# A recommender tower on one core: zero matmuls ahead of some transposes, and chunk 6's layer pieces moved

## The diff under test

It adds a helper that multiplies zeros with zeros and adds the result to `zp`, so values stay as they are. Four such matmuls stand behind each of the z sums 0 and 1 in chunks 1 to 6, three and two ahead of the last two transposes. For the end, the layer pieces of chunk 6 and the first layer's dense part of chunk 7 are placed anew between the transposes, and ScalarE's copy for step 3 of chunk 7 is moved ahead of two activations.

```diff
+            def fill(n):
+
+                for _ in range(n):
+                    nc.tensor.matmul(zp[:, 0:2, :], zeros[:, 0:P], zeros[:, 0:2 * P].rearrange("p (q b) -> p q b", q=2),
+                                     start=False, stop=False, skip_group_check=True)
+
...
             for t in range(1, T - 1):
                 for g in range(G if t < T - 2 else GA):
                     z_sum(t, g)
+                    if g < 2:
+                        fill(4)
                     window(*ORDER[AT_STEP[t, g] + 2])
                     if g == 0:
                         layer1(t - 1, 0)
...
             layer2(t - 1, 0)
             window(t, 2)
             z_sum(t, 1)
+            dense1(t)
+            fill(3)
+            window(t, 3)
             layer2(t - 1, 1)
-            dense1(t)
-            window(t, 3)
             z_sum(t, 2)
+            layer3(t - 1)
+            fill(2)
             window(t, 4)
-            layer3(t - 1)
             z_sum(t, 3)
             z_sum(t, 4)
             last_layer1()
...
             take_window(t, 1)
             relu1(t - 1, 1)
             take_window(t, 2)
+            take_window(t, 3)
             relu2(t - 1, 0)
             relu2(t - 1, 1)
-            take_window(t, 3)
             take_window(t, 4)
             copy_z(t)
```

## What the kernel has to compute

```python
def _L0_rec_ref(xl, x0, w, alpha, hv):          # B, S, F, D, K = 1024, 16, 39, 16, 16
    A = jnp.repeat(x0, s, axis=1)
    Bm = jnp.repeat(xl, f, axis=2).reshape(b, s * f, d)
    return jnp.einsum('bnh,bnd,nk,khd,kd->bkh', A, Bm, alpha, w, hv[..., 0])

e = jnp.stack([tbl_0[ids[:, 0]], ..., tbl_15[ids[:, 15]]], axis=1)
z = _L0_rec_ref(e, r_x0, L0_rec_w, L0_rec_alpha, L0_rec_hv).reshape(1024, -1)
h = jnp.concatenate([z, dense_ctx], axis=1)
h = jnp.maximum(h @ W_top1 + b_top1, 0.0)       # 272 -> 512
h = jnp.maximum(h @ W_top2 + b_top2, 0.0)       # 512 -> 256
y = h @ W_top3                                  # 256 -> 1
```

## Baseline

| what | value |
|---|---|
| time, median of 3 runs | 207.34 us (205.2 to 208.44) |
| the profiled execution's own time | 205.88 us |
| its span in the profile | 204.0 us |
| granted TensorE clock, mean | 1.000 |
| TensorE matmuls | 107.1 us busy (52% of the span) |
| VectorE | 83.8 us (41%) |
| ScalarE | 37.7 us (18%) |
| GpSimd | 76.6 us (38%) |

### Its profile

The page is one execution under the profiler, slowest core; times in us unless marked ns, Lnnn a source line. Parts: engine busy times, 40 slices in busy tenths (PEclk is TensorE's granted clock), DMA queues, the critical chain, the costliest instruction groups (busy, mean ns, idle before and its releaser), DMA issues.

```text
span 204.0 us, 3165 instructions
## 1 busy us (share of the span) xinstructions
PE 107.1 (52%) x1311; PEld 83.0 (41%) x1311; DVE 83.8 (41%) x117; ACT 37.7 (18%) x114; POOL 76.6 (38%) x85
## 2 busy tenths in 40 slices
PE   6940240002111011110111479999999999999995
PEld 1830220002000000000000356778787888788764
DVE  4680010011000000000000578999899999882552
ACT  2300400000010100000000223463433323224311
POOL 4777777777777777777720000000000000000000
PEclk9999999999999999999999999999999999999999
DMA  5999996001000000001000008886868582000000
GB/s 131 343 398 391 244 398 250 6 8 10 6 6 6 6 6 7 7 7 7 6 3 0 0 0 304 276 337 220 321 225 326 162 320 101 3 3 0 3 0 1
DMA packets 7885, 24.74 MB, mean 121 GB/s; under 512 B 2512, under 2 KB 4992, under 8 KB 5824
## 3 DMA queue, kind: packets, MB, share of 16 engines
q1 hardware_dynamic: 4896, 23.35, 32.5%
q0 software_dynamic: 2560, 0.66, 3.3%
q10 hardware_dynamic: 416, 0.54, 0.8%
HBM read 24.54 MB, written 0.00 MB: 120 GB/s over the span
## 4 chain that ended last, share of the span: by engine, by line
PE 44%; issue 43%; another core or an unknown queue 5%; DVE 3%; ACT 2%; DMA 2%; ACTq 0%; DVEq 0%
PE zp L345 9%; PE hp L408 7%; PE hp L382 7%; PE hp L327 5%; PE win L339 5%; PE lk L317 5%; PE hp L377 2%; DVE x_sb L614 2%; DMA x_sb<-in_tab_small 2%; PE hp L445 1%; PE zp L301 1%; ACT tab L692 1%; ACT distance L697 1%; PE hp L301 1%
## 5 line engine op out<-in xcount | busy, mean ns | idle before, releaser
L281 POOL DMA_INDIRECT e_sb<-in_tbl,ids_sb x80 | 76.2, 952 | 26.3 <-issue 24.1
L614 DVE TENSOR_TENSOR x_sb<-x_rep,win 128x1024 f32<-128x1024 f32 (+1 forms) x41 | 47.9, 1190 | 75.4 <-remote 65.7
L327 PE MATMUL hp<-wbd,alpha_sb 128*64 128x128 f32 x80 | 13.3, 385 | 38.7 <-issue 38.7
L327 PEld LDWEIGHTS hp<-wbd,alpha_sb 128*64 128x64 f32 x80 | 8.5, 198 | 41.5 <-issue 41.4
L345 PE MATMUL zp<-x_sb,coef 128*32 128x128 f32 x600 | 24.5, 279 | 0.5 <-DVE x_sb L614 0.5
L339 PE MATMUL win<-ident,e_both 128*128 128x128 f32 x40 | 13.4, 335 | 21.6 <-issue 19.7
L588 DVE SCALAR_TENSOR_TENSOR chosen<-apart_sq,lk 128x416 f32<-128x416 f32 (+1 forms) x16 | 9.6, 602 | 23.0 <-remote 20.9
L339 PEld LDWEIGHTS win<-ident,e_both 128*128 128x128 f32 x40 | 5.7, 142 | 31.0 <-issue 27.2
L382 PE MATMUL hp<-z_sb,w_sb 128*128 128x128 f32 x128 | 16.9, 277 | 0.0
L729 ACT COPY e_both<-e_sb 128x128 f32<-128x128 f32 x40 | 10.9, 296 | 30.3 <-DVE e_sb L599 21.2
L408 PE MATMUL hp<-h_sb,w_sb 128*128 128x128 f32 x120 | 16.4, 279 | 0.1
(11 more groups left out here) (45 smaller groups left out, 66.0 us busy)
## 6 DMA issues: line engine op xcount, KB each, us to landing
x_rep<-in_r_x_a SPq DMA_DIRECT2D x8, 1536.0 KB
x_rep<-in_r_x_b SPq DMA_DIRECT2D x8, 1024.0 KB
e_sb<-in_tbl,ids_sb POOLq DMA_INDIRECT x80
alpha_sb<-in_alpha SPq DMA_DIRECT2D x1, 768.0 KB
w_sb<-in_w_top_z SPq DMA_DIRECT2D x1, 512.0 KB
w_sb<-in_w_top SPq DMA_DIRECT2D x1, 512.0 KB
x_sb<-in_tab_small ACTq DMA_DIRECT2D x1, 432.0 KB
alpha_sb<-in_alpha SPq DMA_DIRECT2D x1, 192.0 KB
```

Of the source, the lines that this page charges most:

```text
L281: pool.indirect_dma_start(e_sb[:, t, f * D:(f + 1) * D], None, tables[f], bass.IndirectOffsetOnAxis(ids_sb[:, t, f:f + 1], 0))\
L327: last = nc.tensor.matmul(coef_bank(g)[W * h:W * (h + 1)], alpha3_sb[:, n // 2 * 2, g, n % 2, :], wbd[:, n % 2].rearrange("p (c h) k -> p ...
L614: nc.vector.tensor_tensor(x_sb[:, k % G, pairs.start:pairs.stop, :], x_rep[:, t % XS, g, pairs.start:pairs.stop, :], win[k % 3][:, 0, :].u ...
```

## Expected

TensorE's in-order queue was taken as the bound: 207.3 us plus 5.4 for the loop's fills plus 0.3 for the end gave 213.0 us, 8 times in 10 between 210.3 and 215.2.

## Timing with the edit

The kernel now needs 2.1% more time.

The changed kernel takes 212.62 us (median of 10 runs) against 207.48 us for the kernel before, 5.1 us more. The ratio is 1.0212 with a 95% interval of 1.0151 to 1.0273: slower, clear of noise, but on which side of 2% is open. This ratio leaves out the slower state of each kernel, the executions more than 1.5% above its fastest; the others average 211.3 against 206.9 us, 4.4 us apart.

A forecast was written before the change was run, and what follows sets the result against it.

The forecast's parts named there:

- TensorE is the bound between 137 and 192 us: Chunk loop: TensorE busy all 14.00 us of a 14 us stretch, so work queued in chunks 1 to 6 moves everything behind.
- A fill matmul costs 0.113 to 0.131 us: Chunks 1 to 6: price of one 256-column zero matmul, from look-ups at 0.44 and 0.51 ns a column.
- The upper price: Added matmuls: 0.131 us each, from nine look-ups of 1,344 columns taking 0.69 us, 0.51 ns a column.
- The 0.15 us of the transpose: Behind z sums: a fill in between may hide 0.15 us, 12 times 1.8 us back; held less likely, left out.
- The sum for the loop: Chunks 1 to 6: 48 fill matmuls cost 5.4 to 6.3 us, nearly all on the path; 5.4 entered the total.
- The end loses 0.3 us: Tail: last products, ending at 196.43 us before, end at about 196.7, about 0.3 us lost.
- The moves: Tail: transpose for step 3 of chunk 7 begins about 1.0 us earlier, the last transpose about 0.8 us later.
- the dealing out: Tail's new order: gains one wait and makes another, with layer 2's second half, activations and last copy before the last transpose.

## Review

### Why the predicted time was right, and which steps were not

In what follows the loop is the stretch from chunk 1's first z sum to chunk 7's, the end is the stretch from there to the last layer 1, a fill is one of the added matmuls on zeros, and a place is a z sum of the loop with four of them behind it.

The main cause: 48 matmuls on zeros were put into TensorE's queue in a stretch in which TensorE is the bound, and each place with four of them lengthens it by a net 0.39 us, twelve places by 4.7 us. The loop takes 61.6 us without them (61.58 and 61.57 in two kernels that have none there) and 66.3 with them (66.28 in the changed kernel, 66.26 with nothing but these fills added). The end adds 0.24 us. Together that is 4.9 us, against 5.1 between the medians and 3.1 to 5.7 by the interval of the ratio. The profiled loop of the kernel before was 62.0 us long, since it began chunk 1 earliest of the kernels with no fills in the loop (127.2 us) and then waited for VectorE's products, 0.34 us.

**TensorE is the bound between 137 and 192 us: right.** It is busy without a gap before and after. As many columns of zeros put into the first 25 us, where TensorE has waits, left the time at 1.004 of before (0.998 to 1.010), though they took 6.8 us. With the fills behind the transposes instead of ahead of them the loop grew by 5.2 us, so it is not the late windows of VectorE that cost.

**A fill matmul costs 0.113 to 0.131 us: a little too much.** One fill at each place takes 0.22 us, four take 0.54, so each further one costs 0.107 us, and 48 would be 5.1 us. The price had been taken from look-ups of 128 to 160 columns each, where a column takes 0.44 to 0.51 ns; here it takes 0.42. The upper price was a misreading: the look-up of 0.69 us stands behind the first layer's dense part, whose matmuls use 16 rows of the array, and its first load starts together with its matmul. The same 1,344 columns behind a layer matmul take 0.58 us in the kernel before (chain, chunk 3), 0.43 ns a column:

```profile
153.26 0.58 PE lk L317 x9
```

The 0.11 us between the two is no price of columns: it goes with where the first load starts, as behind a z sum in the next step. In the Trainium skill, TensorE: Matmul & The Clock Gate, under Back-to-back issue gap, a table gives 262 cycles for 256 columns; at 2.4 GHz an estimate of 0.109 us, and the trace agrees.

**The 0.15 us of the transpose: the step that failed.** A transpose directly behind a z sum takes 0.26 us, one behind a full matmul 0.11. The prediction set aside that a fill in between would hide the difference ("I think it likelier that the first fill pays for the switch itself"), and left both the saving and the first fill's own switch out of its sum. Both things happened. The first fill pays 0.11 us for standing behind the z sum (0.54 less four times 0.107), and the transpose gets its 0.15 us back, 0.26 down to 0.11. So the 1.8 us of twelve transposes did come back in full, against 1.3 us that the first fills pay. The sum for the loop was 5.4 us and is 4.7, twelve times 0.39: about 5.1 for the columns, 1.3 for the loads of the first fills, 1.8 back. What each pays is near the length of its own weight load, 0.10 us in bf16 (median 98 ns) and 0.14 in float32, since behind the 32-column matmuls of a z sum the load of the next full matmul starts together with it, and not 0.11 us ahead. The 16-row matmuls of the dense part do the same to what stands behind them: in the changed kernel's order without fills the transpose behind them took 0.26 us. The Trainium skill, on the same page under Step-by-step: what each phase is for, says that TensorE pulls a weight load ahead of matmuls in flight if the row groups don't conflict or the load goes to the background buffer. The trace agrees for loads behind full matmuls (0.11 us ahead); behind a z sum it shows none pulled ahead, and which of the two conditions is missing there no run here shows.

**The end loses 0.3 us: the size was right, the reason was not.** It is 7.96 us instead of 7.72. The moves were as forecast: the transpose of chunk 7's step 3 comes 1.1 us earlier and the last one 0.7 us later (1.0 and 0.8 were forecast). But the prediction, though it priced the five fills of the end at 0.6 us, put the loss down to the dealing out, which "gains one wait and makes another". With the new order and no fills the end took 7.51 us in its trace, 0.2 less than before. The five fills cost 0.45 net and turn that into a loss. These 0.2 us rest on single traces; the times of that kernel, 0.9992 of before (0.9945 to 1.0039), are too coarse for them. Before, the last products stood back to back behind that of step 3, whose window waited for a copy; in the new order that product starts early and the last transpose is what VectorE waits for, so anything ahead of that transpose counts in full.

**The total.** 207.3 + 5.4 + 0.3 = 213.0 us was forecast and 212.62 measured. The loop was priced 0.7 us too high. That the total is off by only 0.4 us is in part luck: the runs of one kernel scatter by more than that, and the two averages behind the ratio are 4.4 us apart and not 5.1.

### What to carry to other kernels

Before adding filler work to an engine, find a row that shows it idle at that place: where it is busy without a gap, each filler is paid in full, and where it waits, 6.8 us of it cost nothing that could be measured here. Price an inserted matmul with its neighbours: what stands first behind a group of narrow matmuls (such as use only some rows or columns of the array) pays for its own weight load, so an insertion there can take over a cost that another instruction had. And measure a change of order apart from what is inserted with it; here the order gained 0.2 us by its trace, which its fills hid.

### What the runs showed of the hardware

The granted clock in the records does not always go with the length of the matmuls. In the run with one fill at each place the page has the clock at 9 tenths or more throughout, and its row for 116 to 128 us says 1.00 (bounds, length, busy time of TensorE, its weight loads, VectorE, ScalarE, GpSimd, granted clock, DMA share):

```profile
PEclk9999999999999999999999999999999999999999
```

```profile
116.00:128.00 12.00, 9.34 (x99) 6.34 (x100) 7.51 (x8) 2.92 (x8) 0.00 (x0) 1.00 0.43 142
```

Yet its chain has z sums of chunk 0 at 1.01 us that take 0.57 from chunk 1 on:

```profile
123.57 1.01 PE zp L351 x16
...
124.99 1.01 PE zp L351 x16
...
130.53 0.57 PE zp L351 x16
```

The changed kernel's profile is the other way round: it shows a granted clock of half (1.2 GHz) for most of the gathers and full (2.4 GHz) from about 120 us on, when its z sums take 0.57 us.

```profile
PEclk9755555555555555555555599999999999999999
```

The length of the same matmuls is the better witness. It also moves TensorE's busy time on the page: the kernel before has 107.1 us, the one with only the new order 114.7, with the same matmuls and a granted clock of 1.00 in both. Where the switch to full speed falls seems to scatter the times: chunk 1's first z sum began between 125.5 and 130.8 us in the seven traces, whichever change they had, latest where chunk 0's z sums took 1.01 us, and earliest in a run whose z sums took 0.57 from 121 us on. From there on, two kernels with the same loop agreed within 0.02 us, without fills (61.58 and 61.57) and with them (66.28 and 66.26); the exception is the kernel before, with its wait for VectorE in chunk 1. That the clock makes all of that scatter was not tried. For changes of 1 us in this kernel, a stretch of the trace that begins at chunk 1 told more than the medians, as single executions of one kernel lay up to 5.7 us apart.
